# Loading v and u apart, and making one K half of the first unit in plain float32

**Trace summary.** How to read it: one execution, slowest core, us unless ns; L and a number is a source line. 1 busy time by engine, 2 the same in 40 slices (tenths; PEclk the granted TensorE clock), 3 DMA queues, 4 the chain that set the end, 5 groups by cost and what they waited for, 6 DMA issues and landing times.

```text
span 72.1 us, 1754 instructions
## 1 busy us (share of the span) xinstructions
PE 66.9 (93%) x715; PEld 50.9 (71%) x715; DVE 47.7 (66%) x70; ACT 50.2 (70%) x86; POOL 12.0 (17%) x26
## 2 busy tenths in 40 slices
PE   3999998999999999999999999999999999999900
PEld 1325876688768887888878887888878868778900
DVE  3229616849999939925897399253997497474840
ACT  0749159628779499848996998079978994685520
POOL 3000600621099220040004000220003001200000
PEclk9999999999999999999999999999999999999999
DMA  0999999999999998999999999824342616036793
GB/s 0 220 394 359 376 392 423 415 426 415 402 408 372 406 282 276 359 422 417 400 347 414 424 404 368 348 103 164 132 175 116 243 48 275 25 123 280 308 331 123
DMA packets 6631, 21.47 MB, mean 298 GB/s; under 512 B 736, under 2 KB 1376, under 8 KB 6624
## 3 DMA queue, kind: packets, MB, share of 16 engines
q1 hardware_dynamic: 6336, 21.11, 76.6%
q10 hardware_dynamic: 288, 0.26, 1.2%
HBM read 12.98 MB, written 8.39 MB: 297 GB/s over the span
## 4 chain that ended last, share of the span: by engine, by line
PE 79%; DMA 9%; SPq 5%; issue 1%; DVE 1%; ACT 1%
PE py L360 56%; PE py L441 12%; PE pz L427 11%; DMA raw<-packed 9%; SPq L148 4%; SPq L157 1%; DVE raw L308 1%; ACT py L242 1%
## 5 line engine op out<-in xcount | busy, mean ns | idle before, releaser
L360 PE MATMUL py<-x_hi,w_hi 128*128 128x512 f32 (+1 forms) x64 | 26.1, 408 | 0.0
L360 PE MATMUL py<-x_lo,w_hi 128*128 128x512 f32 (+1 forms) x64 | 24.6, 385 | 0.0
L360 PE MATMUL py<-x_hi,w_lo 128*128 128x512 f32 (+1 forms) x64 | 24.6, 384 | 0.0
L308 DVE TENSOR_TENSOR raw<-py,raw 128x512 f32<-128x512 f32 (+1 forms) x31 | 19.6, 666 | 6.8 <-ACT py L242 6.7
L242 ACT ACTIVATE py<-py 128x512 f32<-128x512 f32 (+1 forms) x31 | 16.4, 559 | 8.1 <-PE py L441 6.9
L289 DVE TENSOR_TENSOR x_lo<-raw,x_hi 128x1024 fp32r<-128x1024 f32 x12 | 16.5, 1378 | 5.6 <-ACT x_hi L224 5.6
L234 ACT COPY py<-bias 128x512 f32<-128x512 f32 (+1 forms) x29 | 15.6, 571 | 2.6 <-DVE raw L308 2.6
L360 PEld LDWEIGHTS py<-x_hi,w_hi 128*128 128x128 f32 x64 | 12.0, 188 | 3.8 <-issue 0.4
L224 ACT CAST x_hi<-raw 128x1024 fp32r<-128x1024 f32 x12 | 12.5, 1045 | 2.1 <-DMA raw<-packed 2.1
L360 PEld LDWEIGHTS py<-x_hi,w_lo 128*128 128x128 f32 x64 | 12.0, 188 | 2.7 <-DVE w_lo L278 0.2
L360 PEld LDWEIGHTS py<-x_lo,w_hi 128*128 128x128 f32 x64 | 12.0, 188 | 2.1
(11 more groups left out here) (20 smaller groups left out, 11.4 us busy)
## 6 DMA issues: line engine op xcount, KB each, us to landing
raw<-packed SPq DMA_DIRECT2D x12, 768.0 KB, 7.7
outT<-raw SPq DMA_DIRECT2D x14, 512.0 KB, 4.7
raw<-packed SPq DMA_DIRECT2D x12, 256.0 KB, 6.3
outT<-raw SPq DMA_DIRECT2D x3, 256.0 KB, 2.1
w_raw<-wT ACTq DMA_DIRECT2D x2, 128.0 KB, 3.9
outT<-raw SPq DMA_DIRECT2D x2, 128.0 KB, 2.2
cond_fc<-bias_in SPq DMA_DIRECT2D x1, 129.0 KB, 4.9
```

The costliest lines, as they stand in the source:

```text
L308: nc.vector.tensor_tensor(x, y_of(u), x, ALU.add).then_inc(added, 1)
L360: return nc.tensor.matmul(y_of(u), w[:, c, o * P:(o + 1) * P], x[g % XR][:, c * BANK + lo:c * BANK + hi], start=u < LATE_BIAS and (n, c) = ...
```

**Old kernel.**

- time, median of 3 runs (lowest to highest): 73.54 us (72.89 to 73.56)
- the profiled execution's own time: 73.77 us
- its span: 72.1 us
- TensorE matmuls: 66.9 us busy, 93% of the span
- VectorE / ScalarE / GpSimd: 47.7 / 50.2 / 12.0 us busy
- chain that ended last: TensorE / DMA / issuing on SyncE's queue: 79% / 9% / 5%
- granted TensorE clock: 9 tenths or more in all 40 slices
- DMA: 21.47 MB, mean 298 GB/s

**Computes.**

```python
z1 = jnp.einsum('bfi,bir->bfr', x, v[:, 0]) / inch     # inch = 256
z = jnp.einsum('bfr,bor->bfo', z1, u[:, 0]) / r        # r = 16
y = jnp.einsum('bfi,oi->bfo', x, W) + fc_bias + z + b
return x + jax.nn.gelu(y, approximate=False)
```

**Change tried.** The side piece is cut in two, `v` and `u` (128 KB each). The `v` pieces of groups 0 and 1 are queued ahead of group 2's x; the `u` pieces come behind all early x and v, those of groups 2 and 3 behind the whole load of group 4. `ranks` waits for `x0`, `x1` and `v`, `finish` for `u`. In unit 0 only K half 0 is a plain float32 product; its K half 1 and both halves of unit 1 come from split operands, and half 1 is split before half 0.

```diff
-PIECES = {"x0": (0, BANK), "x1": (BANK, BANK), "side": (X_LEN, V_LEN + U_LEN)}
+PIECES = {"x0": (0, BANK), "x1": (BANK, BANK), "v": (X_LEN, V_LEN), "u": (X_LEN + V_LEN, U_LEN)}
+FIRST_HALVES = (1, 0)
...
-            for g, piece in ((0, "side"), (2, "x0"), (2, "x1"), (1, "side"),
-                             (3, "x0"), (3, "x1"), (2, "side"), (3, "side")):
+            for g, piece in ((0, "v"), (1, "v"), (2, "x0"), (2, "x1"), (3, "x0"), (3, "x1"),
+                             (2, "v"), (3, "v"), (0, "u"), (1, "u")):
                 load_piece(g, piece)
             for g in range(EARLY, G):
+                if g == EARLY + 1:
+                    load_piece(2, "u")
+                    load_piece(3, "u")
                 sp.dma_start(raw[g][:, :], packed[g]).then_inc(landed[g]["all"], 16)
...
-            for c in range(C):
+            for c in FIRST_HALVES:          # ScalarE; VectorE likewise
                 split_w(c)
                 split_x_unit(c)
...
-            def first_unit():
-                for c in range(C):
-                    pe.wait_ge(w_landed[c], 16)
-                    pe.wait_ge(landed[0][f"x{c}"], 16)
-                    nc.tensor.matmul(y_of(0), w_raw[:, c, 0:P], x_unit(c), start=c == 0, stop=False,
-                                     skip_group_check=True)
+            def raw_half():
+                pe.wait_ge(w_landed[0], 16)
+                pe.wait_ge(landed[0]["x0"], 16)
+                nc.tensor.matmul(y_of(0), w_raw[:, 0, 0:P], x_unit(0), start=True, stop=False,
+                                 skip_group_check=True)
+
+            def first_units():
+                raw_half()
+                for n, c in enumerate(FIRST_HALVES):
+                    units = (0, 1) if n == 0 else (1,)
+                    pe.wait_ge(w_hi_ready, n + 1)
+                    pe.wait_ge(x_hi_ready, n + 1)
+                    pe.wait_ge(w_lo_ready, n + 1)
+                    for u in units:
+                        main_pass(u, 0, c, start=(u, n) == (1, 0))
+                        main_pass(u, 2, c)
+                    pe.wait_ge(x_lo_ready, n + 1)
+                    for u in units:
+                        last = main_pass(u, 1, c)
+                return last
...
             def finish(k):
+                for g in (2 * k, 2 * k + 1):
+                    if g < EARLY:
+                        pe.wait_ge(landed[g]["u"], 16)
...
-            first_unit()
-            early_unit(1).then_inc(main_done, 1)
+            first_units().then_inc(main_done, 1)
```

More of the change, by code:

```diff
@@ L275, in _, with split_w, split_x_unit @@
         def _(dve):
-            def split_w(c):
-                dve.wait_ge(w_hi_ready, c + 1)
+            def split_w(c, n):
+                dve.wait_ge(w_hi_ready, n + 1)
                 nc.vector.tensor_tensor(w_lo[:, c, :], w_raw[:, c, :], f32(w_hi[:, c, :]),
                                         ALU.subtract).then_inc(w_lo_ready, 1)
-            def split_x_unit(u):
+            def split_x_unit(u, n=None):
                 cols = slice(u % 2 * BANK, (u % 2 + 1) * BANK)
-                dve.wait_ge(x_hi_ready, u + 1)
+                dve.wait_ge(x_hi_ready, (u if n is None else n) + 1)
                 nc.vector.tensor_tensor(x_lo[u // 2 % XR][:, cols], x_unit(u), f32(x_hi[u // 2 % XR][:, cols]),
@@ L318, in _ @@
                     .then_inc(mask_ready, 1)
-            for c in range(C):
-                split_w(c)
-                split_x_unit(c)
+            for n, c in enumerate(FIRST_HALVES):
+                split_w(c, n)
+                split_x_unit(c, n)
             split_x_unit(2)
@@ L354, in _, with main_pass @@
             PASSES = (w_hi, x_hi), (w_hi, x_lo), (w_lo, x_hi)
-            def main_pass(u, n, c):
+            def main_pass(u, n, c, start=False):
                 w, x = PASSES[n]
@@ L361, in main_pass @@
                                         x[g % XR][:, c * BANK + lo:c * BANK + hi],
-                                        start=u < LATE_BIAS and (n, c) == (0, 0), stop=False, skip_group_check=True)
+                                        start=start, stop=False, skip_group_check=True)
             def wait_seed(u):
@@ L394, in first_pair @@
                         pe.wait_ge(x_hi_ready, C * (u // C) + c + 1)
-                        main_pass(u, 0, c)
+                        main_pass(u, 0, c, start=c == 0)
                         main_pass(u, 2, c)
@@ L415, in ranks @@
                 for g in range(2 * rounds[0], 2 * (rounds[-1] + 1)):
-                    for piece in (PIECES if g < EARLY else ("all",)):
+                    for piece in (("x0", "x1", "v") if g < EARLY else ("all",)):
                         pe.wait_ge(landed[g][piece], 16)
```

**After the run.** Change in run time: +0.66%.

The changed kernel takes 73.78 us (median of 14 runs, 73.63 to 74.15); the kernel before took 73.55 us beside it (14 runs, 72.88 to 74.12). The ratio is 1.0066, with a 95% interval of 1.0036 to 1.0097: a little slower, where 0.35 us less was forecast. Over all executions the means are 73.83 and 73.46 us.

What follows compares the result with a forecast made beforehand. TensorE was taken to bound the kernel. Gains of about 0.4 us (stall) and 0.05 us (start), at most 0.47 us by unit 4, were taken as 0.35 us: 73.54 - 0.35 = 73.2 us, range 72.7 to 73.7.

Steps and rivals of the forecast that it cites:

- TensorE bounds the kernel from the first rank matmuls on: After 11.28 us the chain of waits is one row of TensorE matmuls, with no wait worth naming until the last GELU.
- The stall ahead of the first rank matmuls: Rank matmuls start at 11.28 us behind group 1's side piece, could start near 10.85 us; v queued earlier removes about 0.4 us.
- The start gains almost nothing: Ahead of units 2 and 3, two plain steps and nine passes replace four and six; the gain is about 0.05 us.
- my own sum: At the start: half 1's weights near 5.0 us, casts of 0.41 and 0.61 us, nine passes ending near 8.05 us.
- Unit 4 must wait for the split of group 2: Unit 4 needs group 2 split, ready at 11.82 us; it started at 12.29 us, so at most 0.47 us is gained.
- The way to slower that I named: Small v pieces at half pace land group 2 0.65 us later; unit 4 starts at 12.5 us, time 73.75 us.

**Why the prediction was wrong.**

The main cause of the slower time (73.78 us against 73.55 us) is the new start. K half 1 is split first, and its weights land only at 5.33 us, after a transfer of 4.08 us; with the casts of weights and of x behind them, TensorE's first split pass starts only at 6.36 us. Before, TensorE used that time for the other plain half of unit 0, which needs no cast. Three runs show it. The new start with the old loads took 73.83 us beside 73.42 us, as long as the whole change (73.78 us). The change with half 1 split from half 0's weights, so that nothing early waits for its own, took 73.30 us, and unit 4 started 0.39 us earlier (11.93 instead of 12.32 us); the first split pass came 0.42 us earlier, 0.31 us of it because the weights' cast no longer stood behind the last arrival. The change with half 0 split first, same work and same loads, took 73.11 us, and in the shortest of its executions the first split pass started at 5.24 us.

One row of the kernel before bears on the point of the start below. It is TensorE's load of half 1's weights for the plain product (start, duration, line, operation, idle before):

```profile
5.46 0.19 PEld L375 LDWEIGHTS py<-raw,w_raw 128*128 128x128 f32 x1 [0.43 <-DMA w_raw<-wT]
```

Point by point:

- **TensorE bounds the kernel from the first rank matmuls on.** Right: after 6.36 us the chain of waits is TensorE alone up to the last GELU, and whatever shifted the start showed in the time: over the eight profiled executions unit 4 starts between 11.62 and 12.78 us, and the span ends 59.4 to 59.8 us after that start in each of them.
- **The stall ahead of the first rank matmuls, about 0.4 us, goes away.** The stall did go from the trace (the rank matmuls follow the last pass by 0.32 us instead of 0.66 us), but 0.4 us was not the typical price. The step that failed is to read it from one execution. The kernel before with that wait left out (group 1's rank products take group 0's v) and its transfers untouched took 73.32 us beside 73.44 us (ratio 1.0018, 0.9980 to 1.0056). The new pieces with the old start took 73.45 us beside 73.42 us (ratio 0.9995, 0.9946 to 1.0045), which by itself leaves room for a gain of 0.4 us. With the new start and the old loads the rank matmuls follow the last pass by 0.32 us too: TensorE comes late enough that the stall isn't met. Two things move by more than the stall between executions: the casts of group 2 started at 8.35 us in one trace and at 9.81 us in another, with the same bytes ahead of them; and the pair of units 2 and 3 started at 7.95 us in one and at 8.95 us in another with the same TensorE program up to there.
- **The start gains almost nothing, 0.05 us.** This is the mis-sized term, and it decided the sign. I let half 1's weights land near 5.0 us, though ScalarE's row only showed them in by 5.44 us, and the row above shows TensorE waiting 0.43 us for them until 5.46 us. With 5.44 us my own sum gives 5.44 + 1.02 + 2.05 = 8.51 us for the pair of units 2 and 3, a loss of 0.4 us that cancels the stall. After the change they landed at 5.33 us in the profiled execution and at 5.52 us in the one with the old loads. TensorE went on at 6.36 us and not at 6.0 us, the nine passes took 2.14 us and not 2.05 us, and the pair started at 8.50 us and not at 8.05 us. Counting from the arrival of half 1 makes it plain: the changed start needs 8.50 - 5.33 = 3.17 us to the pair, the old one 8.11 - 5.44 = 2.67 us and 7.95 - 5.42 = 2.53 us in two executions, and 8.95 - 5.40 = 3.55 us only in one whose plain steps ran at half pace. Less TensorE work (two plain steps and nine passes instead of four and six) was no gain, as it came with a longer way from the last arrival.
- **Unit 4 must wait for the split of group 2, so that no more than 0.47 us can be gained.** It was no bound, as the same bytes ahead of group 2 did not mean the same arrival: in the change group 2 was split at 11.30 us, a microsecond before unit 4, and with half 0 split first unit 4 started at 11.62 us, 0.67 us earlier than in the trace of the kernel before, with group 2 ready at 10.60 us.
- **The way to slower that I named, smaller pieces that delay group 2, did not happen.** With the new pieces and the old start, group 2's casts began at 8.35 us, not later than the 9.81 us of the kernel before, and no cost showed in the time. The way to slower was the late start, which I had seen but priced at the favourable end.

What was lost was the good end of the distribution. Executions of the kernel before lie between 72.88 and 74.12 us; those of the change between 73.63 and 74.15 us. The plain half 0 was over by 5.83 us in the change, and TensorE then stood still until 6.36 us in any case, so an execution in which the plain steps run at full pace gains nothing from it. If unit 4 starts 59.5 us before the end of the span, as in the traces, the spans put it at 12.3 to 12.9 us in the change's 14 executions (71.8 to 72.4 us) and at 11.3 to 12.9 us in 25 of the kernel before (70.8 to 72.4 us); this is an estimate. That the wait explains the whole shift of the lower end is argued from the traces; a trace of one of the shortest executions of the kernel before was not taken.

The late arrival fits the Trainium skill, page "DMA: Bandwidth & Descriptors", section "Issuing engines are not separate DMA queues": transfers from different issuing engines run on the same 16 DMA engines and interleave. Here the weights are issued from ScalarE's queue at 1.2 us and share the engines with x from SyncE's queue; 128 KB took 4.08 us, and from 2.8 to 5.3 us the engines were busy throughout (DMA share 1.06). How much of the 4.08 us the sharing costs, no run here separates.

**What to carry to other kernels.**

At the start of a kernel, count from the last transfer that lands and add what stands between it and the bounding engine. Here an operand that needs no preparation was worth more at that point than fewer matmul steps, and preparing first what lands first was worth 0.67 us in the medians (73.11 against 73.78 us). A stall on a transfer of some tenths of a microsecond, seen in one execution, is a sample; ask whether it is met when the other engines are a little later or the transfers a little earlier, before giving it a price. Where executions spread, compare the lower and upper ends as well as the medians: here a wait put in ahead of everything showed as a lost lower end.

**What the runs showed of the hardware.**

In these traces TensorE begins at half its pace (matmuls on zeros follow each other in 0.42 us), and it reaches the full one at different times. In the profiled execution with the new pieces and the old start, plain steps followed each other in up to 0.85 us and weight loads took 0.29 to 0.34 us up to the one at 6.96 us; in the one without the wait for the side piece, weight loads took 0.19 us from 6.14 us on; with half 0 split first they took 0.19 us already at 4.24 us. From the load of the third plain step to the first one behind the plain steps it is 0.70 us without the wait for the side piece (5.44 to 6.14 us) and 1.54 us with the new pieces and the old start (5.42 to 6.96 us). With more matmuls on zeros ahead, the pace doubled among the zeros themselves, near 5.0 us: 512 columns in 0.42 us are 1.2 GHz, two matmuls of 512 columns in 0.43 us are 2.4 GHz. The busy time by windows of TensorE with the pieces alone (window, us, busy, granted clock, DMA share, GB/s) doesn't show it:

```profile
5.40:5.80 0.40, 0.40 (x2) 1.00 1.03 394
6.20:6.60 0.40, 0.40 (x2) 1.00 1.09 377
8.20:9.00 0.80, 0.80 (x5) 1.00 0.86 297
```

The granted clock stands at 1.00 in all three, so here the level had to be read from the pace of equal steps. TensorE had been working on zeros since about 1.26 us in all these executions. The Trainium skill, page "TensorE: Matmul & The Clock Gate", section "Part 1: The HAM clock gate", says that the gate has two rates, half and full, and that the moment of the change differs between runs of the same kernel; the pace in these traces agrees with the first, and with the second as far as two kernels with the same TensorE program up to there can show it.
